# Split keys and queries on every second partition, and one semaphore for each copy of the keys

## The chip, the cores and the metric

The kernel runs on one core of one Trainium2 chip. The metric is the device time of one execution in microseconds. The profile is of one execution, taken by the hardware profiler; its span is shorter than the time of the same execution by what lies around it.

## The reference

Eight sequences of 512 tokens with 128 channels go through a "macaron" layer: half a feed-forward part, attention, and half a feed-forward part again.

```
x = x + 0.5 * ffn(layernorm(x))      # mixture of 8 experts, top 1, capacity 512 tokens, over all 8*512 tokens
x = x + attn(layernorm(x))
x = x + 0.5 * ffn(layernorm(x))

attn: q, k, v = x @ w_qkv            # 16 heads of 8 channels
      local:  each block of 64 queries sees 192 keys, of which the window
              -32 <= key - query <= 31 and the range 0 <= key < 512 are kept; softmax; times v
      global: every query sees every 64th key; softmax; times v
      (local + global) @ w_out + b_out
ffn:  softmax of x @ wg, argmax expert, gate; gate * (W[e] x + b[e])
```

What matters here is the local part: for every head and every block of 64 queries, logits against the 128 keys around the block, the mask, the row maximum, the exponential, and the product with v.

## The kernel before

**The pipeline.** Work goes in rounds, `ROUNDS`, one for each i of -2 to 11. In a round each stage handles another sequence: `x` and `p` (load, first layernorm), `g` (routing), `a` (first experts), `b` (q, k, v and the maxima of the local logits), `c` (the local attention itself), `d` and `e`, `f` (second layernorm and second experts). The order of the instructions within a round is written out by hand for each engine in its `body`; each engine takes them strictly in that order, and semaphores tie them. So the b stage runs in eight rounds, one for each sequence; in the text they are called b rounds 1 to 8.

**The split.** TensorE takes q and k as fp16, so each is cut into a high and a low part, and three products are summed: `TERMS = 3`. A pair of heads has 2 x 8 channels, times 3 terms that is `STACK = 48` rows that are contracted. Below them stand 64 rows for the mask and the block's queries (`W`), so 112 rows (`MROW`) in stage b, and two more with the row maxima (`ROWS = 114`) in stage c. The operands lie in `ks` (the keys, stationary) and `qx` (the queries, moving), each with two buffers, of shape [114 partitions, 8 pairs, 2, 512] fp16. In `ks` the index 2 is `v`, the copy: copy 0 begins at the key 32 before token 0 and serves even blocks, copy 1 begins 64 keys later and serves odd blocks. In `qx` it is `j`, the head within its pair; the rows of head j = 0 hold zeros where j = 1 is, and the other way round, so `qx` is cleared once.

**How the operands get there.** Everything goes through DRAM, on the SP queue, in `stack` (lines 368 to 386): `q3` to `q_dram` and `k3` to `k_dram` (128 partitions each), wait for the first, then two transfers of 24 rows each into `qx` (line 380, 192 KB each), wait for the second, then the two copies of 48 rows each into `ks` (line 385, 384 KB each). The rows lie on partitions 0 to 47. All of these move 1 KB at a time. Both copies count on one semaphore, `k_stacked`. `constant_rows` (lines 410 to 415) fills partitions 48 to 113 of both operands once for each buffer: for buffer 0 early, and for buffer 1 in b round 1, directly behind the two copies of the keys. `place_max` (lines 388 to 402) brings the row maxima through DRAM to partitions 112 and 113 of `qx`, from where stage c of the next round uses them.

**Who waits.** On TensorE `logits(r, "b", 0)` and `logits(r, "b", 1)` stand one behind the other (lines 784 and 785), ahead of `experts(r, 1, "e", 0)`, and behind the experts' products of stage a. `logits(r, "b", 0)` waits for `k_stacked` to reach its full count, for `q_spread`, and in the first two b rounds for the constant rows. Each block of logits is 8 matmuls (line 682). VectorE turns and reduces each block's logits in `block_max` (line 1216); TensorE transposes these (`maxima_turned`), VectorE takes the maximum of four (`query_max`, line 1222), and `place_max` follows. On the SP queue, behind `stack`, stand a wait for `k_stacked` (line 427), then the store of a finished sequence, the load of a new one, and `place_max`.

Of the kernel before, what the change touches and what calls it, by code (L numbers as in the profile page):

```python
# [37 lines left out]
F32 = mybir.dt.float32  # L38
# [8 lines left out]
SEQ = 512  # L47
# [5 lines left out]
W = 64  # L53
# [4 lines left out]
PAIRS = H // 2  # L58
ROUTES = TILES * 2 * E
TERMS = 3  # L60
STACK = 2 * DH * TERMS
MROW = STACK + W
STACKED = 2 * 16
ROWS = MROW + 2
SCALE = float(DH) ** -0.5
EPS = 1e-5
# [36 lines left out]
def build(nc, x, w_q, w_k, w_v, w_out, b_out, w_gate, w_exp, b_exp, const, k_rows, q_rows, out):  # L103
# [3 lines left out]
    with ExitStack() as ctx:  # L107
# [6 lines left out]
        q_dram = nc.dram_tensor("q_parts", (P, TERMS, SEQ), F16).ap()  # L114
        k_dram = nc.dram_tensor("k_parts", (P, TERMS, KEYS), F16).ap()
# [96 lines left out]
        def signal(name, count):  # L212
            per[name] = count
            sems[name] = sem(name)
# [26 lines left out]
        signal("k_lo_ready", 1)  # L241
        signal("q_in_dram", 16)
        signal("k_in_dram", 16)
        signal("k_stacked", STACKED)
        signal("q_spread", 2 * 16)
        for half in range(2):
            signal(f"max_in_dram{half}", 16)
# [96 lines left out]
        @block.sync  # L344
        def _(sp):
            def weights():

                sp.dma_start(cst[:, :], const).then_inc(consts_loaded, 16)
                sp.dma_start(wg_s[:, :], w_gate).then_inc(gate_loaded, 16)
                sp.dma_start(we_s[:, :], w_exp).then_inc(experts_loaded, 16)  # L350
                sp.wait_ge(zeros_ready, 1)
                for t in range(TILES):
                    for f in range(2):
                        at = (2 * t + f) * E
                        sp.dma_start(bexp_s[at:at + E, f, t, :], b_exp).then_inc(weights_loaded, 16)
                for dst, src in ((wq_s, w_q), (wk_s, w_k), (wv_s, w_v), (wo_s, w_out), (bout_s, b_out)):
                    sp.dma_start(dst[:, :], src).then_inc(weights_loaded, 16)

            def load(r):

                if r.i >= 0:
                    sp.wait_ge(read["T"], r.emptied("T", "a_bias"))
                    sp.nop(nofuse=True)
                    sp.wait_ge(sems["xn_ready0"], (r.seq("x") - 1) * TILES)
                    sp.nop(nofuse=True)
                sp.dma_start(x0[r.buf("x")][:, :, :], x_v[r.seq("x")]).then_inc(x_loaded[r.buf("x")], 16)

            def stack(r):

                pb = r.buf("b")  # L370
                sp.wait_ge(sems["q_lo_ready"], r.nth("q_lo_ready", 1, "b"))
                sp.nop(nofuse=True)
                sp.dma_start(q_dram, q3[:, :, :]).then_inc(sems["q_in_dram"], 16)
                sp.wait_ge(sems["k_lo_ready"], r.nth("k_lo_ready", 1, "b"))
                sp.nop(nofuse=True)
                sp.dma_start(k_dram, k3[:, :, :]).then_inc(sems["k_in_dram"], 16)
                sp.wait_ge(sems["q_in_dram"], r.nth("q_in_dram", 16, "b"))
                sp.nop(nofuse=True)
                for j in range(2):
                    sp.dma_start(qx[pb][24 * j:24 * j + 24, :, j, :], q_dram.rearrange("(c j d) t w -> j (d t) c w", c=PAIRS, j=2)[j])\  # L380
                        .then_inc(sems["q_spread"], 16)
                sp.wait_ge(sems["k_in_dram"], r.nth("k_in_dram", 16, "b"))
                sp.nop(nofuse=True)
                for v in range(2):
                    sp.dma_start(ks[pb][0:STACK, :, v, :], k_dram.rearrange("(c jd) t w -> (jd t) c w", c=PAIRS)[:, :, v * W:v * W + SEQ])\
                        .then_inc(sems["k_stacked"], 16)

            def place_max(r):

                for half in range(2):  # L390
                    if r.ran("b"):
                        sp.wait_ge(sems[f"max_placed{half}"], r.last(f"max_placed{half}", "b"))
                        sp.nop(nofuse=True)
                    sp.wait_ge(read["O"], r.emptied("O", f"b_mt{half}"))
                    sp.nop(nofuse=True)
                    sp.dma_start(m_dram[:, half, :, :], nmax[:, half, :]).then_inc(sems[f"max_in_dram{half}"], 16)
                    sp.wait_ge(sems[f"max_in_dram{half}"], r.nth(f"max_in_dram{half}", 16, "b"))
                    sp.nop(nofuse=True)
                    for j in range(2):
                        sp.dma_start(qx[r.buf("b")][MROW + j:MROW + j + 1, :, j, half * SEQ // 2:(half + 1) * SEQ // 2],  # L400
                                     m_dram.rearrange("(c j) a u q -> a j c (u q)", j=2)[half, j].unsqueeze(0))\
                            .then_inc(sems[f"max_placed{half}"], 16)

            def store(r):

                sp.wait_ge(sems["y_ready"], r.nth("y_ready", TILES, "f"))
                sp.nop(nofuse=True)
                sp.dma_start(out_v[r.seq("f")], y[:, :, :]).then_inc(sems["stored"], 16)

            def constant_rows(i):  # L410

                sp.dma_start(ks[i][STACK:ROWS, :, :, :].rearrange("r c v w -> r c (v w)"), k_rows.unsqueeze(1).broadcast_to([W + 2, PAIRS, 2 * SEQ]))\
                    .then_inc(rows_loaded[i], 16)
                sp.dma_start(qx[i][STACK:ROWS, :, :, :].rearrange("r c v w -> r c (v w)"), q_rows.unsqueeze(1).broadcast_to([W + 2, PAIRS, 2 * SEQ]))\
                    .then_inc(rows_loaded[i], 16)

            def body(r):
                if r.i < 0:
                    load(r)
                if r.i == 0:  # L420
                    constant_rows(0)
                if "b" in r.stages:
                    stack(r)
                if r.i == 1:
                    constant_rows(1)
                if "b" in r.stages and ("f" in r.stages or "x" in r.stages):
                    sp.wait_ge(sems["k_stacked"], r.nth("k_stacked", STACKED, "b"))
                    sp.nop(nofuse=True)
                if "f" in r.stages:
                    store(r)  # L430
                if r.i >= 0 and "x" in r.stages:
                    load(r)
                if "b" in r.stages:
                    place_max(r)

            def buffers(i):

                sp.wait_ge(spread_cleared[i], 1)
                sp.nop(nofuse=True)

            rounds(body, {-1: weights, 1: lambda: buffers(0), 2: lambda: buffers(1)})

            sp.wait_ge(sems["stored"], 16 * NB)

        @block.gpsimd
        def _(pool):
# [7 lines left out]
            def second_buffers():  # L454
                pool.wait_ge(sems["xn_ready0"], TILES)
                nc.gpsimd.memset(va[1][:, :, :, :], 1.0).then_inc(buffers_ready[1], 1)
                nc.gpsimd.memset(qx[1][0:STACK, :, :, :].bitcast(F32), 0.0).then_inc(spread_cleared[1], 1)

            def hold(r, f, stage):

# [85 lines left out]
        def _(pe):  # L546
# [117 lines left out]
            def logits(r, stage, n):  # L664

                use = f"{stage}_s{n}"
                s, pb = s_bank[use], r.buf(stage)
                if n == 0 and stage == "b":
                    pe.wait_ge(sems["k_stacked"], r.nth("k_stacked", STACKED, "b"))
                    pe.wait_ge(sems["q_spread"], r.nth("q_spread", 2 * 16, "b"))  # L670
                    if r.seq("b") < 2:
                        pe.wait_ge(rows_loaded[pb], 2 * 16)
                        pe.wait_ge(spread_cleared[pb], 1)

                if n == 0 and stage == "c":
                    pe.wait_ge(sems["max_placed0"], r.nth("max_placed0", 2 * 16, "c"))
                if n == BLOCKS // 2 and stage == "c":
                    pe.wait_ge(sems["max_placed1"], r.nth("max_placed1", 2 * 16, "c"))
                rows = MROW if stage == "b" else ROWS
                pe.wait_ge(read[s], r.claim(s, use))  # L680
                for c in range(PAIRS):
                    last = nc.tensor.matmul(bank[s][:, c * P:(c + 1) * P], ks[pb][0:rows, c, n % 2, (n // 2) * P:(n // 2 + 1) * P],  # L682
                                            qx[pb][0:rows, c, :, n * W:(n + 1) * W], start=True, stop=True, skip_group_check=True)
                last.then_inc(full[s], 1)
# [332 lines left out]
        def _(dve):  # L1017
# [4 lines left out]
            for n in bank:  # L1022

                nc.vector.memset(bank[n][:, :] if n == "O" else bank[n][:, 0:E], 0.0).then_inc(read[n], 1)
            nc.vector.memset(qx[0][0:STACK, :, :, :].bitcast(F32), 0.0).then_inc(spread_cleared[0], 1)

            def casts():

# [387 lines left out]
```

## Time and profile before

| | |
|---|---|
| median of 3 runs | 445.12 us (443.82 to 445.89) |
| the profiled execution | 443.38 us |
| its span | 441.5 us |
| TensorE matmul busy | 353.7 us, 80% |
| VectorE busy | 336.9 us, 76% |
| ScalarE busy | 248.4 us, 56% |
| GpSimd busy | 174.8 us, 40% |
| mean granted TensorE clock | 0.945 |
| DMA | 26.75 MB, mean 61 GB/s |

The busy shares are means over the rounds. From about 100 us to 400 us TensorE and VectorE are both near nine tenths busy in each slice of the page; the DMA engines are busy in one or two slices of each round and idle in the rest.

### The profile page before, as it was taken

The numbers are of one execution on the slowest core, as the hardware profiler recorded it, in microseconds if no ns is written. First come the engines' busy times: TensorE is split into PE (matmuls) and PEld (weight loads), VectorE is DVE, ScalarE is ACT, GpSimd is POOL, SyncE is SP. The second block draws the span as 40 slices with busy tenths as digits, with TensorE's granted clock in tenths as the row PEclk, the third lists the DMA queues.
The fourth block names the chain that finished last, engine by engine and source line by source line (L and its number), as shares of the span: only waits on it lengthen the run. The fifth ranks groups of instructions, "written<-read, shape, count | busy, mean of one in ns | idle before, by whom it ended". The sixth has DMA issues, their size and how long they took to land.

```text
span 441.5 us, 11637 instructions
## 1 busy us (share of the span) xinstructions
PE 353.7 (80%) x4419; PEld 238.6 (54%) x4419; DVE 336.9 (76%) x969; ACT 248.4 (56%) x600; POOL 174.8 (40%) x255
## 2 busy tenths in 40 slices
PE   0284684987898988999989898999999886898673
PEld 0222432864784576557755676476747564675320
DVE  6754778387978897899788978896799675966554
ACT  0332431773486659756875497658865891385223
POOL 4435042204222536353725473348235831033325
PEclk9997887798999999999999999999999996999859
DMA  5700594081018000910082006300630072000000
GB/s 168 172 28 0 132 159 114 6 169 41 3 43 145 26 3 5 184 49 3 4 170 63 3 4 153 57 3 3 149 62 4 4 158 51 4 4 26 0 25 24
DMA packets 26723, 26.75 MB, mean 61 GB/s; under 512 B 3884, under 2 KB 22380, under 8 KB 26668
## 3 DMA queue, kind: packets, MB, share of 16 engines
q1 hardware_dynamic: 26668, 26.01, 27.3%
q8 instruction: 35, 0.57, 0.6%
q14 instruction: 20, 0.16, 0.1%
HBM read 17.09 MB, written 8.91 MB: 59 GB/s over the span
## 4 chain that ended last, share of the span: by engine, by line
PE 35%; DVE 28%; DMA 22%; ACT 8%; issue 4%; POOL 1%; SPq 1%; DVEq 0%; POOLq 0%; ACTq 0%
DMA ks<-k_parts 16%; DVE xn L1067 8%; PE bank_S L682 6%; ACT scaled L867 6%; DMA k_parts<-k 5%; DVE rmax L1216 4%; PE bank_Y L627 4%; PE bank_T L574 4%; PE bank_O L701 3%; PE bank_Y L618 3%; DVE st L1037 3%; PE bank_Y L620 3%; PE bank_Y L619 3%; PE bank_T L564 2%; PE bank_T L710 2%
## 5 line engine op out<-in xcount | busy, mean ns | idle before, releaser
L867 ACT ACTIVATE scaled<-bank_Y,gms 128x128 f32<-128x128 f32 x336 | 93.7, 378 | 75.8 <-PE bank_Y L620 75.0
L682 PE MATMUL bank_S<-qx,ks 114*128 114x128 f16 (+1 forms) x1024 | 75.2, 224 | 16.9 <-DMA ks<-k_parts 9.6
L1216 DVE TRANSPOSE_TENSOR_REDUCE rmax<-bank_S 128x32 f32<-128x1024 f32 x64 | 77.3, 1229 | 6.4 <-PE bank_S L682 6.4
L682 PEld LDWEIGHTS bank_S<-qx,ks 114*128 114x128 f16 (+1 forms) x1024 | 64.0, 100 | 30.4 <-DMA ks<-k_parts 13.9
L882 ACT ACTIVATE pr<-bank_S 128x1024 f32<-128x1024 f32 x64 | 65.1, 1032 | 18.5 <-PE bank_S L682 17.8
L480 POOL TENSOR_TENSOR twos<-scaled 128x256 f32<-128x256 f32 x32 | 24.4, 761 | 96.7 <-ACT scaled L867 96.7
L466 POOL TENSOR_TENSOR rstd<-ve,mhalf 128x4 f32<-128x4 f32 x24 | 24.5, 1020 | 89.5 <-DVE ve L1045 89.5
L618 PE MATMUL bank_Y<-we_hi,xt_lo 128*128 128x512 f16 x128 | 52.3, 409 | 7.4 <-DVE odd L1145 3.0
L619 PE MATMUL bank_Y<-we_hi,xt_hi 128*128 128x512 f16 x128 | 52.0, 406 | 0.0
L620 PE MATMUL bank_Y<-we_lo,xt_hi 128*128 128x512 f16 x128 | 51.7, 404 | 0.0
L1067 DVE TENSOR_SCALAR xn<-x,mv,rstd 128x128 f32<-128x128 f32 x96 | 46.7, 575 | 5.5 <-POOL rstd L466 5.5
L564 PE MATMUL bank_T<-cst,xn 128*128 128x128 f32 x96 | 21.7, 320 | 23.9 <-DVE xn L1067 12.4
L496 POOL TENSOR_TENSOR fours<-scaled 128x512 f32<-128x512 f32 x20 | 25.8, 1288 | 33.4 <-ACT scaled L867 33.4
L701 PE MATMUL bank_O<-pr,va 128*9 128x64 f32 x2048 | 37.4, 219 | 0.0
L618 PEld LDWEIGHTS bank_Y<-we_hi,xt_lo 128*128 128x128 f16 x128 | 13.1, 102 | 41.3 <-issue 28.0
L701 PEld LDWEIGHTS bank_O<-pr,va 128*9 128x9 f32 x2048 | 29.1, 90 | 8.0 <-issue 3.4
L1145 DVE SCALAR_TENSOR_TENSOR acc<-bank_Y,gms,acc 128x128 f32<-128x128 f32 x64 | 22.0, 344 | 10.4 <-PE bank_Y L620 9.5
L564 PEld LDWEIGHTS bank_T<-cst,xn 128*128 128x128 f32 x96 | 12.6, 152 | 30.6 <-DVE onesb L1031 10.1
L1079 DVE TENSOR_REDUCE lmax<-bank_T 128x4 f32<-128x32 f32 (+1 forms) x11 | 2.3, 207 | 31.5 <-PE bank_T L574 31.5
L1037 DVE BATCH_NORM_STATS2 st<-x 128x6 f32<-128x128 f32 x96 | 20.7, 277 | 3.3 <-POOL x L486 2.1
L935 ACT ACTIVATE osb<-bank_O 128x512 f32<-128x512 f32 x32 | 19.3, 603 | 6.8 <-PE bank_O L701 6.8
L620 PEld LDWEIGHTS bank_Y<-we_lo,xt_hi 128*128 128x128 f16 x128 | 13.2, 103 | 17.5 <-issue 4.1
(117 smaller groups left out, 688.1 us busy)
## 6 DMA issues: line engine op xcount, KB each, us to landing
ks<-k_parts SPq DMA_DIRECT2D x16, 384.0 KB, 7.8
k_parts<-k SPq DMA_DIRECT2D x8, 432.0 KB, 2.9
q_parts<-q SPq DMA_DIRECT2D x8, 384.0 KB, 2.4
qx<-q_parts SPq DMA_DIRECT2D x16, 192.0 KB
ks<-in_k_rows SPq DMA_DIRECT2D x2, 1056.0 KB
qx<-in_q_rows SPq DMA_DIRECT2D x2, 1056.0 KB
x<-in_x SPq DMA_DIRECT2D x8, 256.0 KB, 2.9
out<-y SPq DMA_DIRECT2D x8, 256.0 KB, 2.3
```

The source lines that it names most:

```text
L496: nc.gpsimd.tensor_tensor(fours[:, :, :], scaled[1][:, t % 2, 0:4, :], scaled[1][:, t % 2, 4:8, :], ALU.add)\
L564: last = nc.tensor.transpose(T[:, t * P:(t + 1) * P], xn[f][:, t, :], ident)
L618: nc.tensor.matmul(out, lo, we_hi[:, cols], start=True, stop=False, skip_group_check=True)
L619: nc.tensor.matmul(out, hi, we_hi[:, cols], start=False, stop=False, skip_group_check=True)
L620: nc.tensor.matmul(out, hi, we_lo[:, cols], start=False, stop=True, skip_group_check=True).then_inc(full[f"Y{n}"], 1)
L682: last = nc.tensor.matmul(bank[s][:, c * P:(c + 1) * P], ks[pb][0:rows, c, n % 2, (n // 2) * P:(n // 2 + 1) * P], qx[pb][0:rows, c, :, n * ...
L701: last = nc.tensor.matmul(O[32 * c:32 * c + VW, j * P + (n % 2) * W:j * P + (n % 2 + 1) * W], va[pb][:, n, h, :], pr[n % 2][:, h, :], star ...
L867: last = nc.scalar.activation(scaled[f][:, t % 2, slot, :], bank[n][:, (e - first) * P:(e - first + 1) * P], ACT.Copy, scale=gms[:, t, f, ...
L882: nc.scalar.activation(pr[n % 2][:, :, :].rearrange("p h w -> p (h w)"), bank[s][:, :], ACT.Exp).then_inc(read[s], 1)
L1037: last = nc.vector.bn_stats(st[f][:, t, :], src[:, t, :])
L1067: nc.vector.tensor_scalar(xn[f][:, t, :], src[:, t, :], mv[f][:, t, 0:1], rstd[f][:, t:t + 1], ALU.subtract, ALU.mult)\
L1216: nc.vector.tensor_reduce(rmax[:, n // 4, :, n % 4, :], bank[s][:, :].rearrange("p (h v q) -> p h v q", v=2, q=32), AX.X, ALU.max, apply_t ...
```

## The change

1. The 48 split rows of `ks` and `qx` go to partitions 0, 2, ..., 94 instead of 0 to 47. Of the mask's rows, 48 go to partitions 1, 3, ..., 95 between them, and the last 18 rows (16 of the mask, the two for the maxima) stay on partitions 96 to 113. The contraction has the same rows in another order.
2. So `constant_rows` issues two transfers for each operand instead of one (48 rows and 18 rows), and since `qx` is now cleared over partitions 0 to 95, the constant rows of `qx` wait for the clearing.
3. The two copies of the keys count on semaphores of their own. `logits(r, "b", 0)` waits for copy 0, `logits(r, "b", 1)` for copy 1; the SP queue waits for both.

```diff
-                    sp.dma_start(qx[pb][24 * j:24 * j + 24, :, j, :], q_dram.rearrange("(c j d) t w -> j (d t) c w", c=PAIRS, j=2)[j])\
+                    sp.dma_start(qx[pb][STACK * j:STACK * (j + 1):2, :, j, :], q_dram.rearrange("(c j d) t w -> j (d t) c w", c=PAIRS, j=2)[j])\
                         .then_inc(sems["q_spread"], 16)
...
-                    sp.dma_start(ks[pb][0:STACK, :, v, :], k_dram.rearrange("(c jd) t w -> (jd t) c w", c=PAIRS)[:, :, v * W:v * W + SEQ])\
-                        .then_inc(sems["k_stacked"], 16)
+                    sp.dma_start(ks[pb][0:2 * STACK:2, :, v, :], k_dram.rearrange("(c jd) t w -> (jd t) c w", c=PAIRS)[:, :, v * W:v * W + SEQ])\
+                        .then_inc(sems[f"k_stacked{v}"], 16)
...
-                sp.dma_start(ks[i][STACK:ROWS, :, :, :].rearrange("r c v w -> r c (v w)"), k_rows.unsqueeze(1).broadcast_to([W + 2, PAIRS, 2 * SEQ]))\
-                    .then_inc(rows_loaded[i], 16)
-                sp.dma_start(qx[i][STACK:ROWS, :, :, :].rearrange("r c v w -> r c (v w)"), q_rows.unsqueeze(1).broadcast_to([W + 2, PAIRS, 2 * SEQ]))\
-                    .then_inc(rows_loaded[i], 16)
+                for dst, src in ((ks[i], k_rows), (qx[i], q_rows)):
+                    if src is q_rows:
+                        sp.wait_ge(spread_cleared[i], 1)
+                        sp.nop(nofuse=True)
+                    sp.dma_start(dst[1:2 * STACK:2, :, :, :].rearrange("r c v w -> r c (v w)"),
+                                 src[0:STACK].unsqueeze(1).broadcast_to([STACK, PAIRS, 2 * SEQ])).then_inc(rows_loaded[i], 16)
+                    sp.dma_start(dst[2 * STACK:ROWS, :, :, :].rearrange("r c v w -> r c (v w)"),
+                                 src[STACK:W + 2].unsqueeze(1).broadcast_to([W + 2 - STACK, PAIRS, 2 * SEQ])).then_inc(rows_loaded[i], 16)
...
-                    sp.wait_ge(sems["k_stacked"], r.nth("k_stacked", STACKED, "b"))
+                    sp.wait_ge(sems["k_stacked0"], r.nth("k_stacked0", 16, "b"))
+                    sp.nop(nofuse=True)
+                    sp.wait_ge(sems["k_stacked1"], r.nth("k_stacked1", 16, "b"))
...
-                nc.gpsimd.memset(qx[1][0:STACK, :, :, :].bitcast(F32), 0.0).then_inc(spread_cleared[1], 1)
+                nc.gpsimd.memset(qx[1][0:2 * STACK, :, :, :].bitcast(F32), 0.0).then_inc(spread_cleared[1], 1)
...
+                if n == 1 and stage == "b":
+                    pe.wait_ge(sems["k_stacked1"], r.nth("k_stacked1", 16, "b"))
                 if n == 0 and stage == "b":
-                    pe.wait_ge(sems["k_stacked"], r.nth("k_stacked", STACKED, "b"))
+                    pe.wait_ge(sems["k_stacked0"], r.nth("k_stacked0", 16, "b"))
                     pe.wait_ge(sems["q_spread"], r.nth("q_spread", 2 * 16, "b"))
                     if r.seq("b") < 2:
-                        pe.wait_ge(rows_loaded[pb], 2 * 16)
+                        pe.wait_ge(rows_loaded[pb], 4 * 16)
...
-            nc.vector.memset(qx[0][0:STACK, :, :, :].bitcast(F32), 0.0).then_inc(spread_cleared[0], 1)
+            nc.vector.memset(qx[0][0:2 * STACK, :, :, :].bitcast(F32), 0.0).then_inc(spread_cleared[0], 1)
```

## Rows read from the trace of the kernel before

**Rows 1.** Page, part 4: the chain that ended last, shares by line.
```profile
DMA ks<-k_parts 16%; DVE xn L1067 8%; PE bank_S L682 6%; ACT scaled L867 6%; DMA k_parts<-k 5%; DVE rmax L1216 4%; PE bank_Y L627 4%; PE bank_T L574 4%; PE bank_O L701 3%; PE bank_Y L618 3%; DVE st L1037 3%; PE bank_Y L620 3%; PE bank_Y L619 3%; PE bank_T L564 2%; PE bank_T L710 2%
```
**Rows 2.** Waits: who waited for whom; us in total, times, longest us.
```profile
PEld bank_S L682 <- DMA ks<-k_parts: 13.9, 8, 4.8
PE bank_S L682 <- DMA ks<-k_parts: 9.6, 8, 4.0
...
SPq L428 <- DMA ks<-k_parts: 65.0, 8, 8.6
```
**Rows 3.** Timeline, TensorE: start, us, what, [idle before]; the eight b rounds' first logits.
```profile
61.05 1.07 PE L682 MATMUL bank_S<-qx,ks 112*128 112x128 f16 x16 [0.17 <-DMA ks<-k_parts]
...
102.29 1.19 PE L682 MATMUL bank_S<-qx,ks 112*128 112x128 f16 x16 [2.40 <-DMA ks<-k_parts]
...
143.01 1.07 PE L682 MATMUL bank_S<-qx,ks 112*128 112x128 f16 x16 [1.45 <-DMA ks<-k_parts]
...
188.76 1.07 PE L682 MATMUL bank_S<-qx,ks 112*128 112x128 f16 x16 [0.61 <-DMA ks<-k_parts]
...
234.40 1.07 PE L682 MATMUL bank_S<-qx,ks 112*128 112x128 f16 x16 [0.38 <-DMA ks<-k_parts]
...
280.06 1.07 PE L682 MATMUL bank_S<-qx,ks 112*128 112x128 f16 x16 [0.40 <-DMA ks<-k_parts]
...
324.43 1.07 PE L682 MATMUL bank_S<-qx,ks 112*128 112x128 f16 x16 [0.20 <-DMA ks<-k_parts]
...
367.61 1.89 PE L682 MATMUL bank_S<-qx,ks 112*128 112x128 f16 x16 [3.98 <-DMA ks<-k_parts]
```
**Rows 4.** Timeline, VectorE: the idle gaps beside these, b rounds 2, 4 and 8.
```profile
102.95 2.38 DVE L1216 TRANSPOSE_TENSOR_REDUCE rmax<-bank_S 128x32 f32<-128x1024 f32 x2 [2.00 <-PE bank_S L682]
105.73 0.35 DVE L1145 SCALAR_TENSOR_TENSOR acc<-bank_Y,gms,acc 128x128 f32<-128x128 f32 x1 [0.40 <-PE bank_Y L620]
...
192.77 0.35 DVE L1145 SCALAR_TENSOR_TENSOR acc<-bank_Y,gms,acc 128x128 f32<-128x128 f32 x1 [0.75 <-PE bank_Y L620]
...
368.68 1.25 DVE L1216 TRANSPOSE_TENSOR_REDUCE rmax<-bank_S 128x32 f32<-128x1024 f32 x1 [3.61 <-PE bank_S L682]
370.90 0.35 DVE L1169 SCALAR_TENSOR_TENSOR acc<-bank_Y,gms,acc 128x128 f32<-128x128 f32 x1 [0.96 <-PE bank_Y L620]
```
**Rows 5.** Timeline of the SP queue (issues), b round 4.
```profile
179.33 0.82 SPq L385 DMA_DIRECT2D ks<-k_parts  x2
```
**Rows 6.** Chain in order of time, b round 4: start, us, what.
```profile
179.69 9.02 DMA ks<-k_parts
```
**Rows 7.** Windows: busy us of each engine, then clock, DMA share, GB/s.
```profile
178.00:179.00 1.00, 1.00 (x6) 0.29 (x3) 0.96 (x2) 0.45 (x2) 0.00 (x0) 1.00 0.75 287
...
183.00:186.00 3.00, 3.00 (x11) 1.10 (x11) 2.93 (x7) 2.73 (x6) 0.91 (x2) 1.00 1.16 130
...
66.00:72.00 6.00, 2.88 (x32) 1.75 (x30) 5.89 (x11) 1.45 (x5) 2.10 (x4) 1.00 0.73 180
```
**Rows 8.** Timelines of the SP queue, TensorE and VectorE, end of b round 1.
```profile
74.51 1.35 SPq L400 DMA_DIRECT2D qx<-max_parts  x2
...
77.30 1.86 PE L682 MATMUL bank_S<-qx,ks 114*128 114x128 f16 x16 [2.24 <-issue]
...
77.77 1.12 DVE L1067 TENSOR_SCALAR xn<-x,mv,rstd 128x128 f32<-128x128 f32 x4 [1.13 <-POOL rstd L466]
```
**Rows 9.** SP's own waits from 50 to 80 us: us, times, longest.
```profile
SPq L398 <- DMA max_parts<-nmax: 3.1, 1, 3.1
```
**Rows 10.** Windows: b round 8, TensorE's clock behind the idle stretch.
```profile
367.60:370.00 2.40, 2.39 (x18) 1.99 (x19) 1.25 (x1) 0.00 (x0) 0.00 (x0) 0.50 0.38 115
```
**Rows 11.** Groups of instructions, shapes apart: the memsets; busy us, mean ns.
```profile
L457 POOL MEMSET qx<- 48x4096 f32 x1 | 3.5, 3504 | 0.0
L1025 DVE MEMSET qx<- 48x4096 f32 x1 | 3.5, 3472 | 0.8 <-issue 0.8
L456 POOL MEMSET va<- 128x1152 f32 x1 | 1.1, 1058 | 0.0
```

More of the change, by code:

```diff
@@ L62 @@
 MROW = STACK + W
-STACKED = 2 * 16
 ROWS = MROW + 2
@@ L243, in build @@
         signal("k_in_dram", 16)
-        signal("k_stacked", STACKED)
+        signal("k_stacked0", 16)
+        signal("k_stacked1", 16)
         signal("q_spread", 2 * 16)
```

## The prediction

> **What bounds the kernel now.** I read the chain of waits first. The transfer of the key copies has the largest share of it, 16% [rows 1]; of 441.5 us that is some 70 us. That is no measure of what a faster transfer is worth: the chain runs over it in each of the eight b rounds, but TensorE does other work meanwhile. The table of waits gives the worth: TensorE sat idle for these transfers 9.6 us in 8 waits, the longest 4.0 (the 13.9 of the weight loads are the same waits seen from the queue ahead of it) [rows 2]. The timeline shows them one by one: 0.17, 2.40, 1.45, 0.61, 0.38, 0.40, 0.20 and 3.98 us [rows 3]. Then VectorE beside them, because a wait that only moves to VectorE gives nothing: in b round 2 it idles 2.00 us for the same logits and 0.40 us a little later for the next experts' products, in b round 8 it idles 3.61 and 0.96 us; in round 4 it doesn't wait for the first logits, but 0.75 us for the product that TensorE makes behind them [rows 4]. So both engines lose here what TensorE loses, and the eight places lie one behind the other in the order of the rounds: what is won in one is kept.
>
> **How long the transfer is and why.** In b round 4 the two copies are issued from 179.33 us on [rows 5]; the second lands 9.02 us after 179.69 [rows 6]. In the stretch 183 to 186 us the 16 DMA engines are busy 1.16 of the time for 130 GB/s: 16 x 1.16 / 130 = 143 ns of an engine for each KB. In 178 to 179 us, where `q3` and `k3` go out from 128 partitions, it is 16 x 0.75 / 287 = 42 ns; the constant rows on partitions 48 to 113 cost 16 x 0.73 / 180 = 65 ns (66 to 72 us) [rows 7]. The engines are occupied and slow; they neither wait for the issue nor are they too few. The transfer that is crowded onto 48 neighbouring partitions pays 3.4 times what the one over 128 pays. That speaks for a limit on the side of the partitions.
>
> The Trainium skill says why ("SBUF — State Buffer", section "Door 1: The DMA port swizzle"): partitions p and p + 32 share a port in groups of four, and 64 and up have the other eight ports. By it partitions 0 to 47 have 8 rows on each of four ports, 4 on four others and none on the last eight; 0, 2, ..., 94 have 4 rows on eight ports and 2 on the other eight. The busiest port then carries half. By the page's rate of 27.2 GB/s for a port, the estimate for q and k together (24 KB in each row) is 7.1 us before and 3.5 after. The trace agrees so far as the 9.02 us go; that the rest of a port helps, no row of before shows.
>
> **Part 1: every second partition.** The cost of a KB is not in the trace for this layout. Bounds: 42 ns (as from 128 partitions) and 143 ns (nothing gained; more is a rival below). I take 70 ns: half of 143 is 72, as half as many rows share a neighbourhood, and the nearest layout, the constant rows, has 65. The 768 KB of the copies take 768 / 130 = 5.9 us now, at 70 ns 2.9 us, 3.0 less; the 384 KB of the queries ahead of them share the engines, but start before the crowd is there; I give them 0.6 us, half of what the same ratio would give half of the bytes. The second copy lands 3.6 us earlier. At 42 ns it would be 5.9 - 1.7 = 4.2 plus the 0.6: the bounds are 0 and 4.8.
>
> Matmuls: the contraction has 112 and 114 rows as before, and a matmul's 128 columns are the same: 0. Clearing `qx` over 96 partitions instead of 48: POOL takes 3504 ns for 4096 elements on 48 partitions and 1058 for 1152 on 128, 0.86 and 0.92 ns for an element of a partition: partitions are free, so 0 on VectorE and POOL [rows 11]. Were they not, VectorE's 3.5 us at the start would double; I keep that for the upper end.
>
> **Part 2: four transfers of constants.** Two more issues of about 0.4 us each on the SP queue [rows 5], for either buffer. Behind the first stands a load that is not wanted before the next round, behind the second the wait for the key copies, 65.0 / 8 = 8 us long [rows 2]: hidden. The new wait before the q rows: the clearing on VectorE ends near 6 us, ahead of the issue; 0. In b round 1 the constants come behind the key copies and delay the first row maxima: SP waits 3.1 us for these to reach DRAM [rows 9], 1.8 in a quiet round. If the constants are through earlier (they start 3.6 us earlier, and spread over more partitions), that is 1.3 to 1.9 us. TensorE waited 2.24 us for them at 77.30; but behind it stand transposes that need VectorE's layernorm, which begins at 77.77 [rows 8] and ends at 78.9. They could end at 79.1 instead of 80.0: the term is 0.85 us (0 to 1.9).
>
> The skill has a rule on the side of the engines ("DMA: Bandwidth & Descriptors", section on why a DMA increments its semaphore by 16): a transfer takes the largest number up to 16 that divides its rows. By it the 66 constant rows use 11 engines, and the new 48 and 18 use 16 and 9; the queries' 24 rows keep 12. At 65 ns a KB that alone would shorten the constants (2112 KB) from 12.5 to some 10 us. It would also free the maxima, so the sum is the same by either.
>
> **Part 3: two semaphores.** The copies go through the same engines in order, so copy 0 should be through half the copies' time before copy 1: 3.0 us now, 1.5 with the faster rate. The first logits (8 matmuls, some 0.5 us) wait for it alone; then TensorE waits for copy 1, and behind that wait stand the experts' products. With both parts copy 0 lands 5.1 us earlier than what TensorE waits for now, copy 1 3.6 us. Against waits of at most 2.40 in b rounds 1 to 7 nothing is left. In round 8 TensorE runs out of work at 363.6 and the copies' wait ended at 367.6: copy 0 would be there, copy 1 at 364.0, when the first logits are about done. VectorE, which finished at 365.07, starts `block_max` at once.
>
> **The sum.** Rounds 1 to 7: 0.17 + 2.40 + 1.45 + 0.61 + 0.38 + 0.40 + 0.20 = 5.6 us. Round 2 is VectorE's 2.00 + 0.40 as well [rows 4]; in round 4 to 7 VectorE's 0.75 lets 0.6 through. What is late next in these rounds is TensorE's own work ahead of the logits. Round 8: VectorE's 3.61 + 0.96 = 4.57 us. This is more than TensorE's 3.98, since behind the idle stretch TensorE is granted 0.50, the 1.2 GHz level [rows 10], its 16 matmuls take 1.89 instead of 1.07 us, and that product comes late to VectorE. I expect the clock not to fall there. Round 1's maxima: 0.85. Together 11.0 us. 443.4 - 11.0 = 432.4 for the profiled execution; it stands 1.7 us under the median of the runs, 445.1, so the forecast on that is 434.1 us. Most of it holds if the transfer is only half as much faster: at 1.8 us earlier round 2 keeps 1.8 + 0.45 (the first logits ahead), round 8 some 3, the small ones all: 8.5 us.
>
> **Rivals.**
> (a) The transfer's rate doesn't change, since DRAM reads of 1 KB pieces or the engines themselves set it. For: the engines' share is full, and the source changes as well as the partitions between 42 and 143 ns. Against: 143 ns is far above 65 for the constants, which also come from DRAM. Then only the first logits move ahead of the wait: 0.17 + 0.45 + 0.45 + 0.4 + 0.38 + 0.4 + 0.2 in rounds 1 to 7, 0.95 in round 8 (half clock): 3.4 us, 441.7 us.
> (b) The copies land early, and another engine takes over: ScalarE's scaling of the experts' outputs holds the two Y banks that the products behind the logits need. For: it is on the chain with 6% [rows 1]. Against: in round 8 and 2 it idles too. If half of the gain in rounds 2 to 8 is taken so, 5 to 6 us remain: 439.5 us.
> (c) Slower: the transfer to every second partition is slower than to neighbours. The place is the wait for copy 1. It has no cover: TensorE already waits in all eight rounds, so each us that copy 1 lands later costs 8 us, less the 3.4 of the first logits. It decides from (3.4 + 2.2) / 8 = 0.7 us later on, 12% more a KB: 447.3 us; with 1.5 us later 453.7. For: no row of before has a transfer with gaps between its partitions. Against: each row stays eight pieces of 1 KB in either layout, and the engines do the same work on them.
> (d) The clearing doubles, (a) holds: 441.7 + 3.5 = 445.2, no change.
>
> **Chances.** The forecast, between 431 and 437.5: 0.70. (b) 0.10; (a) 0.12; (d) 0.03; (c) 0.05. The range 430.5 to 441.5 leaves out (c), (d) and half of (a), and on the low side little: if the clock stays up in round 1 as well, where it is low for 10 us, 2 to 3 us more are won. Half a percent, 2.2 us, is about what a measurement of this kernel tells from no change. Faster by more (under 442.9): 0.70 + 0.10 + most of (a), 0.90; within: 0.05; slower: 0.05.
>
> **What the profile after would show.** Landing of the key copies at 4 to 5 us instead of the 9.02 of the second; cost of a KB near 70 ns in that stretch; no TensorE wait for the copies over 0.5 us, and in b round 8 no idle stretch and full clock; the constants through some 5 us earlier in b round 1. Wrong: a cost of a KB near 143 ns (a), VectorE's gaps beside the logits unchanged though the waits for the copies are gone (b), or waits for the copies longer than before in all eight rounds (c).

## The result and the profile after

The median is 431.81 us (431.33 to 432.85, 4 runs) against 444.47 us for the kernel before on the same chip: the ratio is 0.9718 (95% interval 0.9679 to 0.9757), 12.7 us faster. The changed kernel ran again beside the later experiments, as e6, with 431.04 us and 0.9724 (0.9684 to 0.9763). The profiled execution of it has a span of 429.7 us, 11.8 us less than before.

The chain of waits is the first thing to look at in the page of the changed kernel. First line: by engine; second: by line.

```profile
PE 48%; DVE 30%; ACT 9%; DMA 5%; issue 5%; POOL 1%; SPq 1%; DVEq 0%; ACTq 0%; POOLq 0%
DVE xn L1075 8%; PE bank_S L690 7%; ACT scaled L875 6%; PE bank_Y L624 5%; DVE rmax L1224 5%; PE bank_T L612 4%; PE bank_O L709 4%; PE bank_Y L625 4%; PE bank_Y L626 4%; PE bank_Y L633 4%; PE bank_T L580 4%; DVE st L1045 2%; DMA max_parts<-nmax 2%; DVE acc L1153 2%; PE bank_T L570 2%
```

The key copies led this list with 16% [rows 1]; now they are not in it. VectorE is as long busy as before (336.0 us against 336.9) and the matmuls 3.6 us less (350.1 against 353.7, with a mean granted clock of 0.954 against 0.945), so most of what went is waiting.

Of TensorE's eight waits for the copies [rows 3] one of 0.64 us is left, in b round 8. The timeline of TensorE there (start, us, what, idle before):

```profile
353.70 1.09 PE L612 MATMUL bank_T<-bexp_s,gmt 64*128 64x512 f32 x2
354.87 0.62 PE L690 MATMUL bank_S<-qx,ks 112*128 112x128 f16 x8
356.12 0.62 PE L690 MATMUL bank_S<-qx,ks 112*128 112x128 f16 x8 [0.64 <-DMA ks<-k_parts]
```

The first logits start as soon as TensorE is free, and it then waits for copy 1 alone. The 8 matmuls take 0.62 us as at the full level of the clock; before, 16 took 1.89 us at half of it [rows 3, 10]. VectorE's gaps of 2.00, 0.40, 3.61 and 0.96 us in b rounds 2 and 8 [rows 4] are gone too: in the changed kernel its timeline has no gap before these instructions.

The transfer itself, b round 4. The timeline of the SP queue (issues) of the kernel before, then of the changed one, and of the latter the windows of the stretch in which the copies move (busy time of each engine, then clock, DMA share, GB/s):

```profile
178.21 0.74 SPq L380 DMA_DIRECT2D qx<-q_parts  x2
188.84 0.40 SPq L408 DMA_DIRECT2D out<-y  x1
```
```profile
171.62 1.66 SPq L380 DMA_DIRECT2D qx<-q_parts  x2
173.38 1.26 SPq L385 DMA_DIRECT2D ks<-k_parts  x2
180.19 0.39 SPq L408 DMA_DIRECT2D out<-y  x1
```
```profile
174.00:178.00 4.00, 3.12 (x46) 1.76 (x34) 3.79 (x9) 2.99 (x7) 2.98 (x4) 1.00 0.99 244
```

A KB costs 16 x 0.99 / 244 = 65 ns of a DMA engine; it was 143 [rows 7]. The store (`out<-y`) is issued as soon as both copies have landed. From the first issue to it are 8.6 us; before it was 188.84 - 178.21 = 10.6. Over b rounds 4 to 8 the means are 8.4 and 10.5 us. The reader should also see what got worse: issuing the queries' two transfers takes 1.66 us, 0.74 before, and the copies' 1.26, 0.82 before [rows 5].

**Where the 11.8 us come from.** VectorE forms the low part of q once in each b round, ahead of the transfers. The start of this instruction in both traces, and in round 8 also of the first `query_max`, tells how much had been won by then. Two of the rows, of the changed kernel and of the kernel before:

```profile
85.84 0.68 DVE L1186 TENSOR_TENSOR q<-qf,q 128x512 f16<-128x512 f32 x1
```
```profile
88.46 0.68 DVE L1178 TENSOR_TENSOR q<-qf,q 128x512 f16<-128x512 f32 x1
```

| from, to | won, us | forecast, us |
|---|---|---|
| up to b round 1 | -0.05 | 0 |
| b round 1 to 2 | 2.67 | 0.17 + 0.85 |
| 2 to 3 | 2.38 | 2.40 |
| 3 to 4 | 1.58 | 1.45 |
| 4 to 5 | 0.79 | 0.61 |
| 5 to 6, 6 to 7, 7 to 8 | 0.55, 0.55, 0.36 | 0.38, 0.40, 0.20 |
| round 8 to its first `query_max` | 4.56 | 4.57 |
| behind it, to the end | -1.6 | 0 |
| sum | 11.8 | 11.0 |

### The profile page after: what moved, and what is told of

It is laid out like the page before. It is cut to its first block, busy times and chain, and to the rows that moved or that the text cites. A ratio compares the mean times of both kernels' runs of the same rounds, so it can differ in the third digit from the quotient of the medians.

```text
span 429.7 us, 11659 instructions
## 1 busy us (share of the span) xinstructions
PE 350.1 (81%) x4419; PEld 238.4 (55%) x4419; DVE 336.0 (78%) x969; ACT 248.7 (58%) x600; POOL 174.7 (41%) x255
## 4 chain that ended last, share of the span: by engine, by line
PE 48%; DVE 30%; ACT 9%; DMA 5%; issue 5%; POOL 1%; SPq 1%; DVEq 0%; ACTq 0%; POOLq 0%
DVE xn L1075 8%; PE bank_S L690 7%; ACT scaled L875 6%; PE bank_Y L624 5%; DVE rmax L1224 5%; PE bank_T L612 4%; PE bank_O L709 4%; PE bank_Y L625 4%; PE bank_Y L626 4%; PE bank_Y L633 4%; PE bank_T L580 4%; DVE st L1045 2%; DMA max_parts<-nmax 2%; DVE acc L1153 2%; PE bank_T L570 2%
## 5 line engine op out<-in xcount | busy, mean ns | idle before, releaser
L690 PE MATMUL bank_S<-qx,ks 114*128 114x128 f16 (+1 forms) x1024 | 76.2, 225 | 8.3 <-DMA qx<-max_parts 4.5
L690 PEld LDWEIGHTS bank_S<-qx,ks 114*128 114x128 f16 (+1 forms) x1024 | 65.3, 101 | 20.3 <-DMA qx<-max_parts 5.5
L624 PE MATMUL bank_Y<-we_hi,xt_lo 128*128 128x512 f16 x128 | 51.4, 402 | 8.1 <-DVE odd L1153 3.5
L626 PE MATMUL bank_Y<-we_lo,xt_hi 128*128 128x512 f16 x128 | 50.8, 397 | 0.0
L570 PEld LDWEIGHTS bank_T<-cst,xn 128*128 128x128 f32 x96 | 12.3, 150 | 29.2 <-DVE onesb L1039 10.1
L1045 DVE BATCH_NORM_STATS2 st<-x 128x6 f32<-128x128 f32 x96 | 20.7, 277 | 3.3 <-POOL x L492 2.1
```

What stands on the lines that cost most here:

```text
L570: last = nc.tensor.transpose(T[:, t * P:(t + 1) * P], xn[f][:, t, :], ident)
L624: nc.tensor.matmul(out, lo, we_hi[:, cols], start=True, stop=False, skip_group_check=True)
L626: nc.tensor.matmul(out, hi, we_lo[:, cols], start=False, stop=True, skip_group_check=True).then_inc(full[f"Y{n}"], 1)
L1045: last = nc.vector.bn_stats(st[f][:, t, :], src[:, t, :])
```

## The experiments

### e1: the transfers by themselves

A kernel with nothing but the transfers, each line of `dma_start` in a loop of its own, with three repeats and a wait after each pair (the line numbers behind `#` are added here):

```diff
+for v in range(2):
+    sp.dma_start(to[0:48, :, v, :], ks[v]).then_inc(done, 16)      # line 48
...
+    sp.dma_start(to[0:96:2, :, v, :], ks[v]).then_inc(done, 16)    # line 52
+    sp.dma_start(to[1:97:2, :, v, :], ks[v]).then_inc(done, 16)    # line 56
+    sp.dma_start(to[64:112, :, v, :], ks[v]).then_inc(done, 16)    # line 60
+    sp.dma_start(to[24:72, :, v, :], ks[v]).then_inc(done, 16)     # line 64
+    sp.dma_start(to[40:88, :, v, :], ks[v]).then_inc(done, 16)     # line 68
...
+for j in range(2):
+    sp.dma_start(tq[24 * j:24 * j + 24, :, j, :], qs[j]).then_inc(done, 16)             # line 72
+    sp.dma_start(tq[48 * j:48 * j + 48:2, :, j, :], qs[j]).then_inc(done, 16)           # line 76
+    sp.dma_start(tq[40 + 24 * j:64 + 24 * j, :, j, :], qs[j]).then_inc(done, 16)        # line 80
```

> No computation of the layer, only transfers from DRAM, each pair three times and alone: two copies of 48 rows of 8 x 1 KB to partitions 0-47, to every second one from 0, to every second one from 1, to 64-111, to 24-71, to 40-87; then the queries' pairs of 24 rows to 0-47, to every second one, to 40-87. Theory (the crowd on neighbouring partitions limits): the second copy lands about 7 to 8 us after its issue on 0-47 and on 64-111, about 4.5 to 5 us on every second partition from 0 or 1. By the Trainium skill's port map ("SBUF - State Buffer", Door 1) 40-87 has at most 4 rows on a port as well, without any gap, so it should be as fast as every second partition, and 24-71, with 8 rows on two ports, as slow as 0-47. Rival (the gaps between partitions themselves matter, say because each row goes out apart): 40-87 and 24-71 are both as slow as 0-47. Rival (DRAM reads limit): all six alike at 7 to 8 us, and the gain in the kernel has another cause. Issue on the SP queue: about 0.4 us without gaps, 0.6 to 0.8 with.

The timeline of the SP queue: start of the first issue of each line, time to the end of its last.

```profile
7.82 15.36 SPq L48 DMA_DIRECT2D to<-k_parts  x6
29.49 12.39 SPq L52 DMA_DIRECT2D to<-k_parts  x6
45.94 12.63 SPq L56 DMA_DIRECT2D to<-k_parts  x6
62.94 15.56 SPq L60 DMA_DIRECT2D to<-k_parts  x6
85.04 14.74 SPq L64 DMA_DIRECT2D to<-k_parts  x6
106.35 10.98 SPq L68 DMA_DIRECT2D to<-k_parts  x6
121.78 8.96 SPq L72 DMA_DIRECT2D tq<-q_parts  x6
133.89 10.02 SPq L76 DMA_DIRECT2D tq<-q_parts  x6
146.47 8.45 SPq L80 DMA_DIRECT2D tq<-q_parts  x6
157.91 5.10 SPq L83 DMA_DIRECT2D out<-in_x  x8
```

A third of the distance between two starts is the time of one pair, with issue and landing:

| rows on partitions | us for a pair of copies |
|---|---|
| 0-47 | 7.2 |
| 0, 2, ..., 94 | 5.5 |
| 1, 3, ..., 95 | 5.7 |
| 64-111 | 7.4 |
| 24-71 | 7.1 |
| 40-87 | 5.1 |

So the gaps are not what makes it fast: 40-87 without gaps is the fastest, and the 0.3 to 0.4 us by which every second partition (from 0) is longer are about what the issue of two such transfers takes more, 0.4 us (below). The slow ones are those that the port map of the Trainium skill ("SBUF — State Buffer", "Door 1: The DMA port swizzle") gives 8 rows on their busiest port, be it one of four (0-47) or of two (24-71); the fast ones have 4. All six times agree with it in order. The sizes were off: I had expected 4.5 to 5 us for every second partition, and half as many rows on the busiest port shortened the pair by 24 to 29%, not by half. The queries' pairs hardly differ, 4.0, 4.2 and 3.8 us. By the map each of these transfers has at most 4 rows on a port, in each of the layouts. The two of a pair are in flight together, though, and together those to 0-47 would have 8 on four ports, those to 40-87 still 4. They differ by 0.2 us only; whether two transfers count together, these runs leave open.

The issues, from the trace's lines for 52 and 48, and for 76 and 72 (ns, min/median/max):

```profile
L48 SPq DMA_DIRECT2D to<-k_parts x6: 303/394/465, 7.8 to 22.7; - x6
...
L52 SPq DMA_DIRECT2D to<-k_parts x6: 554/605/722, 29.5 to 41.3; - x6
...
L72 SPq DMA_DIRECT2D tq<-q_parts x6: 290/339/388, 121.8 to 130.4; - x6
L76 SPq DMA_DIRECT2D tq<-q_parts x6: 759/760/844, 133.9 to 143.2; - x6
```

A gap between the partitions costs 0.2 us of the SP queue for 48 rows and 0.4 for 24.

### e2: the semaphores alone

```diff
+                if n == 1 and stage == "b":
+                    pe.wait_ge(sems["k_stacked1"], r.nth("k_stacked1", 16, "b"))
                 if n == 0 and stage == "b":
-                    pe.wait_ge(sems["k_stacked"], r.nth("k_stacked", STACKED, "b"))
+                    pe.wait_ge(sems["k_stacked0"], r.nth("k_stacked0", 16, "b"))
...
```

> The kernel before with the semaphores alone: rows on 0-47, the first logits wait for copy 0. If the rate of the transfer is the cause, this gives 1 to 4 us: the first logits move ahead of the wait in eight rounds (forecast 3.4 us, 441 us). If the split semaphores were the cause, it gives most of the 12.7 us (432 to 434 us).

Measured: 439.62 us, ratio 0.9899 (0.9864 to 0.9935), 4.5 us faster (2.9 to 6.0) than the 444.17 us of the kernel before on this chip. The forecast of 3.4 us for this lies in the interval, and the span, 438.1, is 3.4 us under the one before. The semaphores alone are not the cause of the 12.7. What is left of TensorE's waits, us in total, times, longest:

```profile
PE bank_S L687 <- DMA ks<-k_parts: 6.6, 5, 3.7
```

### e3: the layout alone

```diff
-                if n == 1 and stage == "b":
-                    pe.wait_ge(sems["k_stacked1"], r.nth("k_stacked1", 16, "b"))
                 if n == 0 and stage == "b":
                     pe.wait_ge(sems["k_stacked0"], r.nth("k_stacked0", 16, "b"))
+                    pe.wait_ge(sems["k_stacked1"], r.nth("k_stacked1", 16, "b"))
```

(against the changed kernel: the first logits wait for both copies)

> The changed kernel with every second partition, but the first logits wait for both copies again. If the rate is the cause, this keeps nearly all: 432 to 434 us, the loss being in b round 8, where the copies still come late (about 0.5 us). If the semaphores carry half of the gain or more, 438 us or above.

Measured: 431.94 us, ratio 0.9737 (0.9686 to 0.9788). The layout alone gives all that can be measured of the gain. The trace still shows what the semaphores are for, in b round 8; TensorE's timeline and the windows:

```profile
355.42 1.87 PE L689 MATMUL bank_S<-qx,ks 112*128 112x128 f16 x16 [1.69 <-DMA ks<-k_parts]
```
```profile
354.50:357.00 2.50, 1.58 (x16) 1.62 (x17) 1.20 (x3) 0.46 (x1) 0.00 (x0) 0.53 0.23 73
357.00:361.00 4.00, 4.00 (x18) 2.37 (x17) 2.93 (x7) 1.06 (x4) 0.00 (x0) 0.50 0.09 26
```

TensorE stands idle for 1.69 us instead of 0.64, and is then granted 0.50 (the 1.2 GHz level) to 361 us. From the low part of q to the first `query_max` this round wins 2.0 us, 4.6 in the changed kernel. Yet the two end alike, since this trace was 1.1 us ahead when round 8 began, and lost 0.5 us behind it, where the changed kernel's lost 1.6.

### e4: the constant rows earlier, in the kernel before

```diff
-                if r.i == 1:
-                    constant_rows(1)
...
                 if r.i >= 0 and "x" in r.stages:
                     load(r)
+                if r.i == 0:
+                    constant_rows(1)
```

> The kernel before, with the constant rows of buffer 1 issued one round earlier, behind the load of round 0, so that they no longer stand between the key copies and the first row maxima. Theory: between the first maxima of b round 1 and the low parts of q in b round 2 the changed kernel won 2.6 us, and the delayed maxima were the cause: this kernel wins 2 to 3 us there (442 us). Rival (another phase of TensorE's clock won it): below 1 us. Its key copies stay as slow, so the eight waits stay.

Measured: 442.63 us, ratio 0.9972 (0.9942 to 1.0002): by time alone, unclear. The trace decides. Between the low parts of q in b rounds 1 and 2 it wins 2.05 us (the changed kernel 2.7, and 2.4 when it ran again), and from there to round 8 only 0.8 us more. The maxima reach the operands without delay, and TensorE no longer waits; its timeline and that of the SP queue:

```profile
75.68 1.90 PE L682 MATMUL bank_S<-qx,ks 114*128 114x128 f16 x16
```
```profile
71.09 0.64 SPq L396 DMA_DIRECT2D max_parts<-nmax  x1
73.01 1.35 SPq L400 DMA_DIRECT2D qx<-max_parts  x2
```

Before, 3.8 us lay between these two issues (70.71 to 74.51) and TensorE began at 77.30 after 2.24 us of waiting [rows 8]. So some 2 of the 2.7 us are the maxima that had queued behind the constants; the other 0.6 I can't place for certain (TensorE's clock comes back to the full level at 79.3 us in the changed kernel, at 82.6 before). This stretch also differs from run to run: e5 and e7, which carry the transfers of the changed kernel with small differences, won 1.1 and 1.5 us in it.

### e5, e6 and e7: another layout, the changed kernel again, and a spare transfer

e5 has the split rows on partitions 40 to 87. The constants therefore go in pieces of 40 and 26 rows without gaps, instead of 48 and 18; all else is as in the changed kernel:

```diff
+FIRSTROW = 40
...
+                    sp.dma_start(qx[pb][FIRSTROW + 24 * j:FIRSTROW + 24 * j + 24, :, j, :], q_dram.rearrange("(c j d) t w -> j (d t) c w", c=PAIRS, j=2)[j])\
...
+                    sp.dma_start(ks[pb][FIRSTROW:FIRSTROW + STACK, :, v, :], k_dram.rearrange("(c jd) t w -> (jd t) c w", c=PAIRS)[:, :, v * W:v * W + SEQ])\
...
+                    for at, a, b in ((0, 0, FIRSTROW), (FIRSTROW + STACK, FIRSTROW, W + 2)):
+                        sp.dma_start(dst[at:at + b - a, :, :, :].rearrange("r c v w -> r c (v w)"),
+                                     src[a:b].unsqueeze(1).broadcast_to([b - a, PAIRS, 2 * SEQ])).then_inc(rows_loaded[i], 16)
```

> The changed kernel with the 48 split rows on partitions 40 to 87, without gaps, the mask's rows on 0 to 39 and 88 to 111, the maxima on 112 and 113 as ever, both semaphores kept. In e1 the pair of copies to 40-87 took 5.1 us from issue to issue and to every second partition 5.5, the queries' pair 3.8 against 4.2. Theory (rows per port, not the gaps): copy 1 lands 0.5 to 1.2 us earlier than in the changed kernel, since the four issues are also some 1.3 us shorter, and the wait of 0.64 us in b round 8 goes: 0 to 1.5 us faster than the changed kernel, 430.3 to 432 us. Rival (only every second partition gives the rate inside the kernel): 438 us or more.

> The changed kernel itself, on the same chip as e5 and e7, so that differences of less than one per cent can be read: 431 to 433 us by every theory.

Measured: e5 433.2 us, ratio 0.9763 (0.9727 to 0.9800), e6 431.04 us. This refutes the rival: inside the kernel too, 48 neighbouring partitions in the right place give nearly all of the gain. From the first issue to the store behind the copies it takes 7.6 to 8.9 us in b rounds 4 to 8, mean 8.1, against 8.0 in e6. But my forecasts are missed, a landing 0.5 to 1.2 us earlier, no wait in b round 8, and 0 to 1.5 us less than the changed kernel; e5 is not faster, and by the medians 2.2 us slower, with intervals that overlap. The four shorter issues (1.56 us instead of 2.9) bring the transfers closer together, and what is won in issuing is lost in moving: a KB costs 16 x 1.10 / 206 = 85 ns from 175 to 179 us, against 65.

```profile
175.00:179.00 4.00, 3.11 (x56) 1.92 (x52) 3.53 (x8) 2.98 (x9) 2.98 (x4) 1.00 1.10 206
```

In b round 8 it was the slow 8.9 us, and what follows is as in e3, the wait, the half clock and a gain of 1.9 instead of 4.4 us:

```profile
357.85 1.95 PE L690 MATMUL bank_S<-qx,ks 112*128 112x128 f16 x16 [1.65 <-DMA ks<-k_parts]
```

Whether this layout is late there in every execution, one trace doesn't tell. The spans of the two traces are 3.7 us apart, 432.5 and 428.8; round 8 makes 2.5 of it. Another 1.3 us were lost between b rounds 1 and 2, where e6 won 2.4 us and e5 1.1: there the first maxima of e5 took 2.8 us from the issue to DRAM to the next (2.3 in e6), and TensorE waited 0.65 us for them (0.25).

e7 puts one more transfer ahead of the copies of the changed kernel:

```diff
+                sp.dma_start(spare[0:2 * STACK:2, :, :], k_dram.rearrange("(c jd) t w -> (jd t) c w", c=PAIRS)[:, :, 0:SEQ]).then_inc(sems["spare_in"], 16)
                 for v in range(2):
```

> The changed kernel with one more transfer of a copy's size (48 rows on every second partition of a tile that nobody reads) ahead of the two copies: they land some 2 to 2.5 us later, and nothing else changes. Theory (the gain is the wait for the copies and nothing else): in b rounds 4 to 7 copy 1 lands now about 1 to 1.7 us before TensorE asks for it, so the waits come back small there (0.3 to 1 us), with 1 to 2 us in b rounds 2 and 3 and 2.5 to 4.5 in b round 8 (with the clock's fall): 5 to 8 us slower than e6, 437 to 440 us. Rival (the gain came from the constant rows, the clock or the layout of the operands): within 2 us of e6.

Measured: 436.9 us, ratio 0.9847 (0.9803 to 0.9891): 5.9 us slower than e6 (5 to 8 were forecast). From the first issue to the store are 9.6 to 10.1 us, 1.9 more in the mean. TensorE's waits return where they were largest:

```profile
99.50 0.62 PE L696 MATMUL bank_S<-qx,ks 112*128 112x128 f16 x8 [0.72 <-DMA ks<-k_parts]
100.51 0.62 PE L696 MATMUL bank_S<-qx,ks 112*128 112x128 f16 x8 [0.39 <-DMA ks<-k_parts]
...
139.52 0.62 PE L696 MATMUL bank_S<-qx,ks 112*128 112x128 f16 x8 [0.50 <-DMA ks<-k_parts]
...
360.64 1.88 PE L696 MATMUL bank_S<-qx,ks 112*128 112x128 f16 x16 [2.94 <-DMA ks<-k_parts]
```

Only the landing was moved, with the layout, the semaphores and the constants' transfers as they were, and half of the gain went. The spans are 5.5 us apart: 3.4 of it were lost in round 8, 1.1 in rounds 2 and 3, and 0.9 in round 1, where the constants too stand behind the spare transfer. In b rounds 4 to 7 no wait came back: I had put 0.3 to 1 us there, so the copies have more in hand than I thought. Round 8 is again the dear one.

## Why the prediction was right

The forecast, 434.1 us in a range of 430.5 to 441.5, was 2.3 us too high; the gain is 12.7 us where 11.0 were forecast. That the sum comes so near is in part luck: in the trace 13.4 us were won by round 8, most of the excess in round 1, and 1.6 were lost again behind it. Its steps:

**The limit lies on the side of the partitions.** Right, and shown by e1: the same bytes from the same place take 5.1 to 7.4 us by where their rows land. Rival (a), that DRAM or the engines set the rate, falls with it; its price, the semaphores alone, is measured by e2 as 4.5 us (forecast 3.4).

**The rate and the landing.** 65 ns for a KB (forecast 70). Counted from the queries' first issue, the landing came 2.1 us earlier in b rounds 4 to 8, not 3.6. The two terms of the forecast apart: from the copies' own first issue they are through in 6.6 us instead of 9.35, 2.7 earlier where I had 3.0; but this issue itself stands 0.64 us later behind the queries' first, where I had 0.6 to be won on the queries. I had counted issues only for the constants and taken the queries' and copies' as unchanged. They grew by 1.36 us together. But shorter issues would not have brought this back: in e5 they are as short as before, and the copies still land 8.1 us after the first issue (8.4 in the changed kernel, 8.0 in e6). So the sign "landing at 4 to 5 us" was missed as well; the second copy landed 5.1 us after its issue in round 8 (8.7 before) and some 6.1 in round 4. That the landing moved less than forecast did no harm, because nearly every wait was shorter than what was left: the sum counts the waits, not the transfer's time, and the row of 16% in the chain [rows 1] never said otherwise.

**The waits of b rounds 2 to 7.** Right within 0.2 us each. Round 2 won the 2.40 us of VectorE's gaps (2.38 measured). The small rest of the others has one sign and one size: rounds 3 to 7 won 0.13 to 0.18 us more than the idle time in their rows. The last product before such a wait is shown as 0.38 us long, while a following one starts 0.22 us after it; so a wait costs what the row says plus these 0.16 us. VectorE's own gaps in rounds 4 to 6, 0.75, 0.53 and 0.55 us against 0.79, 0.55 and 0.55 won, say the same.

**Round 8.** 4.6 us, as forecast (4.57), with the reason given: VectorE's two gaps, the second of which came from the half clock. e3 and e5 show how near the edge it is: both had 1.7 us of idle time there, the clock fell, and some 2.5 us of the gain were lost. The sign "no wait over 0.5 us" was missed by little, with 0.64.

**Round 1's maxima.** The term was too small: 0.85 us forecast, 2.7 won by the trace, of which e4 shows 2.0 for the maxima. The step that failed is "behind it stand transposes that need VectorE's layernorm, which begins at 77.77". The transposes that stand there are those of the sequence's first layernorm, which had long been ready; the ones that need the 77.77 come later, behind four blocks of logits. So nothing caught up with TensorE, and nearly all of its 2.24 us of waiting were won. The rate of the constants was wrong as well. I had them through 5 us earlier, on more engines. The share of the DMA engines did rise, from 0.73 [rows 7] to 0.92 to 1.07, but the GB/s hardly, from 180 to 176 and 196, and behind that both are low:

```profile
60.00:64.00 4.00, 3.59 (x36) 2.35 (x37) 3.90 (x9) 1.98 (x9) 3.26 (x6) 1.00 1.07 176
64.00:68.00 4.00, 2.57 (x22) 1.28 (x20) 3.79 (x12) 1.80 (x7) 1.91 (x5) 1.00 0.92 196
```
```profile
68.00:70.00 2.00, 0.93 (x8) 0.87 (x9) 2.00 (x2) 0.00 (x0) 1.37 (x3) 0.76 0.61 119
```

The DMA engines' work ends at about 71 us, before at 73, so they were through some 2 us earlier. Nor did they begin 3.6 us earlier: with the constants behind them the copies of b round 1 landed only 1.1 us earlier (SP issues the load that waits for them at 60.09 us, 61.18 before). The share fits the Trainium skill's rule for the number of engines ("DMA: Bandwidth & Descriptors", the section on why a DMA increments its semaphore by 16), 11 of 16 before and 16 and 9 now (9 of 16 is 0.56, near the 0.61 at the end). But the rate shows that more engines alone gave these transfers little: a KB cost 16 x 1.07 / 176 = 97 ns of an engine from 60 to 64 us, in which a load runs too, against 65 before. What limits them stays open; it was not tried.

**Two semaphores.** Alone they are worth 4.5 us, beside the layout nothing that the times can show (e3 431.94 us, the changed kernel 431.81). The gains don't add: both take away the same waits. What remains to them is round 8.

**What came back at the end.** 1.6 us of the 13.4 that the profiled execution had won by round 8 were lost behind it. TensorE waited 1.48 us for the last maxima, and then ran at half the clock. The timeline and the window, and the same stretch in e6:

```profile
372.54 1.67 PE L690 MATMUL bank_S<-qx,ks 114*128 114x128 f16 x16 [1.48 <-DMA qx<-max_parts]
```
```profile
372.50:376.00 3.50, 3.46 (x21) 2.23 (x22) 2.56 (x7) 1.94 (x2) 2.62 (x4) 0.55 0.03 2
```
```profile
371.00:375.00 4.00, 3.04 (x30) 1.96 (x29) 2.89 (x14) 1.77 (x2) 1.68 (x2) 1.00 0.03 4
```

In e6 TensorE waited 0.92 us there and the clock did not fall; its span, 428.8 us, is 12.7 us under the one before, all but 0.1 of the 12.8 that it had won. In e7 the wait was longer than in the changed kernel, and the clock stayed up even so:

```profile
379.02 1.07 PE L696 MATMUL bank_S<-qx,ks 114*128 114x128 f16 x16 [1.54 <-DMA qx<-max_parts]
```

From the first `query_max` of round 8 to the next store are 22.2 us in the changed kernel, 20.7 in e7 and 20.0 in e6. So the longer wait alone is worth some 0.6 us of the loss, and the larger part is the clock's, which behind nearly the same wait differs from one execution to the next.

Rivals (b), (c) and (d) are out: no engine took over half of the gain, the gaps slow nothing but the issue, and clearing 96 partitions takes as long as clearing 48, 3472 ns on VectorE in both kernels (the low part of q in b round 1 starts at 47.50 against 47.45 us).

## What to carry to other kernels

A line's share of the chain is not its worth: read the idle time of the engine that waits, place by place, and see whether the next engine waits there too; the sum of these is what a faster transfer can give, however much faster it is. A transfer onto fewer than 128 partitions is worth a look at how many DMA engine nanoseconds a KB costs beside another transfer of the same kernel, and where the order of the rows is free, as in a contraction, another place for them is worth a try: 48 rows on 40-87 instead of 0-47 took 5.1 instead of 7.2 us. And where TensorE runs out of work in a place that nothing hides, look at the granted clock behind it, and count the slower matmuls too.

## What the runs showed of the hardware

- The time of a transfer of 2 x 48 rows to SBUF depends on where the rows lie: 5.1 us on 40-87, 5.5 on every second one from 0, 7.1 on 24-71, 7.2 on 0-47, 7.4 on 64-111 (e1).
- A destination with gaps between its partitions is dearer to issue: 0.60 against 0.39 us for 48 rows, 0.76 to 0.81 against 0.34 for 24.
- TensorE's clock fell to the 1.2 GHz level within idle stretches of 1.69 us (e3, at 354.6 us) and 1.65 (e5, at 357.0), and 0.3 to 0.8 us behind the end of ones of 1.48 (changed kernel, at 372.8), 1.41 (e7, at 248.2) and 2.40 (kernel before, at 103.1). It did not fall at ones of 1.54 (e7, ending at 379.0), 1.53 (changed kernel, at 155.1) and 1.45 us (kernel before, at 143.0). So the length of the stretch alone doesn't tell; each of these falls lasted 3.4 to 6.9 us.

Two of these rows, of e7 with a fall behind it and of the changed kernel without:

```profile
247.79 1.49 PE L696 MATMUL bank_S<-qx,ks 114*128 114x128 f16 x16 [1.41 <-DMA qx<-max_parts]
```
```profile
155.07 1.07 PE L690 MATMUL bank_S<-qx,ks 114*128 114x128 f16 x16 [1.53 <-DMA qx<-max_parts]
```
